# A vision tower on one core: retention in row pairs, gates on GpSimd, nine experts on VectorE, two-chunk norm statistics, and a new order of the steps

## The chip, the core and the metric

The kernel runs on one core of a Trainium2 chip. TensorE (PE in the profile) multiplies matrices and writes PSUM; VectorE (DVE) and ScalarE (ACT) read PSUM and SBUF, GpSimd (POOL) works on SBUF; SyncE (SP) issues every DMA. The metric is the device time of one execution in microseconds (us).

## The reference

```python
h = tok(x)          # per pixel qkv, windows of 4x4 (shifted), 8 heads of 8, softmax, projection
h = concatenate([cls_tok, h], axis=1)              # 1 + 56*56 tokens of 64 channels, 4 images
n = layernorm(h)
Q, K, V = rope(n @ W_Q), rope(n @ W_K), n @ W_V
h = h + ((Q @ K.T) * decay_mask) @ V               # retention, GAMMA = 0.96875
n = layernorm(h)
g = n @ gate_w + gate_b                            # 16 experts, top 2, softmax of the two
moe = sum over the two of w * (relu(n @ w1[e] + b1[e]) @ w2[e] + b2[e])
y = h + layernorm(n + moe) * gamma + beta
```

All data is float32. The kernel computes every expert for every token and multiplies the hidden rows by gates that are zero for all but two experts.

## The kernel before, in words

The tokens are cut into 28 blocks of 448 tokens (8 image rows of one image) and a block 0 for the class token. A block is four chunks of 112 tokens. Each block passes the same stages, spread over about five slots of time, so that five blocks are under way at once: window attention (`w_...` functions: projection to q and k, projection to v, scores, softmax, values, output projection), retention (`r_...`: norm, q and k with their rotation, v, scores, state, near and far output), the gate (second norm, logits, top 2, gates) and the experts (`e_...`: up, relu times gate, down, fold of the two halves, third norm, store).

The order of the work on each engine is written out: a slot has 128 steps, and the tables `PE_AT`, `ACT_AT`, `DVE_AT`, `POOL_AT` and `SP_AT` give each stage of a block its step (a step above 128 means a later slot). Every engine runs its own list in order and stops at the first instruction whose semaphore has not come; so does SP's queue. `BANK` says in which of five PSUM banks a stage writes, and `free(...)` waits for the reader of what was there.

Points that the change touches:

- Retention. `r_rotate` leaves q of all four chunks in rows 0 to 63 of `qk_rot` and k in rows 64 to 127. `r_move_k` copies k down to `k_t`, rows 0 to 63. So the scores (L625), the transposes of k (L628) and the far output (L666) all contract over rows 0 to 63 of the array, one chunk after the other. The state products (L640) have 64 output columns and all write rows 0 to 63 of their bank.
- The fold. The down products of even and odd experts gather in the two halves of `down`; `e_total` copies them to `total`, PE transposes it (L752, four transposes), and VectorE adds the two halves and the residual in two instructions (L1228, L1229).
- The norms. `norm_stats` makes four bn_stats and four bn_aggr; GpSimd's `inverse_root` makes the shift and the scale; ScalarE applies them (L867).
- The gates. VectorE finds top values and their places; GpSimd makes the two weights, one of its three instructions a power of -1 (L1338); VectorE makes the gate matrix in four instructions (`r_gates`, L1203 to L1206); PE transposes it (L698); ScalarE copies it out, SP stores it to `gates_hbm` and spreads it to all partitions as `gate_rows`, four experts a transfer.
- The experts. Odd experts: relu on ScalarE (L940), product with the gate row on GpSimd (L1355). Even experts: both in one VectorE instruction (L1218). The up products alternate between two banks, so expert e + 2 waits until e was taken.
- v of window attention. VectorE finishes `v_tok`, SP stores it to `v_hbm` (L411) and reads it back by head as `v_heads` with eight transfers (L422); the value products (L547) need them.

## Time and profile before

| | |
|---|---|
| median of 3 runs | 856.0 us (850.01, 856.0, 860.01) |
| profiled execution | 861.68 us, span 859.9 us |
| mean granted TensorE clock | 0.955 of full |
| busy: PE, POOL, DVE, ACT | 92%, 72%, 67%, 60% of the span |
| DMA | 130.8 MB, mean 152 GB/s |

Busy shares are means over the whole span; the chain of waits and the idle time ahead of an instruction tell which engine the others wait for. PE's matmuls overlap one another, so that the cost of one is read from the distance between starts, not from its own length. In the timelines a row is a group of equal instructions in sequence: start, length of the group, engine, line, operation and operands, count, and in brackets the idle time of that engine ahead of it with what ended it ("issue" where the profile shows nothing that ended it).

### The profile page before, as it was taken

The numbers are of one execution on the slowest core, as the hardware profiler recorded it, in microseconds if no ns is written. First come the engines' busy times: TensorE is split into PE (matmuls) and PEld (weight loads), VectorE is DVE, ScalarE is ACT, GpSimd is POOL, SyncE is SP. The second block draws the span as 40 slices with busy tenths as digits, with TensorE's granted clock in tenths as the row PEclk, the third lists the DMA queues.
The fourth block names the chain that finished last, engine by engine and source line by source line (L and its number), as shares of the span: only waits on it lengthen the run. The fifth ranks groups of instructions, "written<-read, shape, count | busy, mean of one in ns | idle before, by whom it ended". The sixth has DMA issues, their size and how long they took to land.

```text
span 859.9 us, 21071 instructions
## 1 busy us (share of the span) xinstructions
PE 791.4 (92%) x6723; PEld 569.9 (66%) x6723; DVE 572.6 (67%) x2023; ACT 516.0 (60%) x1141; POOL 620.5 (72%) x914
## 2 busy tenths in 40 slices
PE   1698999999999999999999998999999999999884
PEld 1587877667776677766777666666776667776442
DVE  3434477774787777867777675677777777787641
ACT  2325366764676676766666665666767667665342
POOL 3324478776888877888778885778788787887574
PEclk9975699998999999999999998999999999999998
DMA  2514455655456555565545644565445665455440
GB/s 68 130 30 93 150 175 142 207 157 179 121 183 202 160 161 142 161 202 160 175 132 156 203 157 108 151 182 179 154 125 185 171 190 160 120 169 179 178 179 11
DMA packets 153133, 130.82 MB, mean 152 GB/s; under 512 B 126657, under 2 KB 137409, under 8 KB 152897
## 3 DMA queue, kind: packets, MB, share of 16 engines
q1 hardware_dynamic: 153024, 129.49, 50.1%
q8 instruction: 55, 0.90, 0.4%
q14 instruction: 54, 0.43, 0.1%
HBM read 118.97 MB, written 7.26 MB: 147 GB/s over the span
## 4 chain that ended last, share of the span: by engine, by line
PE 77%; ACT 8%; issue 4%; POOL 2%; DVE 2%; ACTq 0%; POOLq 0%; DVEq 0%
PE up L731 21%; PE down L738 16%; PE bank L547 6%; ACT xn L867 5%; PE bank L568 3%; PE bank L625 3%; PE bank L515 3%; PE bank L594 3%; PE bank L666 3%; PE bank L560 3%; PE bank L656 3%; ACT hidden L940 2%; PE bank L640 2%; PE bank L698 2%; PE bank L689 2%
## 5 line engine op out<-in xcount | busy, mean ns | idle before, releaser
L1355 POOL TENSOR_TENSOR hidden<-hidden,gate_rows 128x448 f32<-128x448 f32 (+1 forms) x232 | 258.1, 1123 | 68.2 <-ACT hidden L940 67.7
L1218 DVE SCALAR_TENSOR_TENSOR hidden<-up,up_bias_neg,gate_rows 128x448 f32<-128x448 f32 (+1 forms) x232 | 154.7, 667 | 72.2 <-PE up L731 70.9
L731 PE MATMUL up<-x_split,up_wh 128*128 128x448 f32 (+1 forms) x464 | 195.3, 421 | 5.2 <-DVE hidden L1218 3.5
L940 ACT ACTIVATE hidden<-up,packed_experts 128x448 f32<-128x448 f32 (+1 forms) x232 | 143.7, 619 | 80.3 <-PE up L731 79.0
L738 PE MATMUL down<-hidden,packed_experts 128*64 128x448 f32 (+1 forms) x928 | 190.8, 543 | 0.4 <-POOL hidden L1355 0.4
L731 PE MATMUL up<-x_split,up_wl 128*128 128x448 f32 (+1 forms) x464 | 172.8, 372 | 0.0
L731 PEld LDWEIGHTS up<-x_split,up_wh 128*128 128x128 f32 x464 | 90.4, 195 | 57.7 <-issue 41.5
L738 PEld LDWEIGHTS down<-hidden,packed_experts 128*64 128x64 f32 x928 | 59.2, 138 | 86.5 <-issue 81.8
L1318 POOL TENSOR_TENSOR mean_neg<-mean_var,minus_one 112x4 f32<-112x4 f32 (+1 forms) x87 | 17.6, 202 | 108.3 <-DVE mean_var L1087 108.2
L731 PEld LDWEIGHTS up<-x_split,up_wl 128*128 128x128 f32 x464 | 91.0, 196 | 3.6
L1320 POOL TENSOR_TENSOR rstd<-var_eps,half_power 112x4 f32<-112x4 f32 (+1 forms) x87 | 88.0, 1012 | 6.8
L547 PEld LDWEIGHTS bank<-probs_t,v_heads 128*64 128x64 f32 x1568 | 54.7, 153 | 17.4 <-issue 16.7
L547 PE MATMUL bank<-probs_t,v_heads 128*64 128x16 f32 x1568 | 57.2, 219 | 8.7 <-issue 8.3
L932 ACT ACTIVATE gates_split<-bank 32x448 fp32r<-32x448 f32 (+1 forms) x29 | 15.2, 524 | 70.8 <-PE down L738 70.8
L1056 DVE TENSOR_TENSOR v_tok<-bank,v_tok 112x256 f32<-112x256 f32 x28 | 11.9, 424 | 65.7 <-ACT v_tok L831 65.7
L851 ACT ACTIVATE att_t<-bank,packed_window 64x224 f32<-64x224 f32 x56 | 24.9, 444 | 39.1 <-PE bank L547 38.4
L867 ACT ACTIVATE xn<-h,shift,rstd 112x128 f32<-112x128 f32 x113 | 46.3, 479 | 2.4 <-POOL shift L1321 2.3
L946 ACT ACTIVATE total<-down 128x448 f32<-128x448 f32 (+1 forms) x29 | 15.5, 534 | 53.5 <-PE down L738 53.5
L867 ACT ACTIVATE x<-h,shift,rstd 112x128 f32<-112x128 f32 x113 | 46.6, 483 | 1.3 <-POOL shift L1321 1.1
L1141 DVE SCALAR_TENSOR_TENSOR state<-state,bank 64x64 f32<-64x64 f32 x108 | 22.9, 212 | 36.1 <-PE bank L640 33.2
L867 ACT ACTIVATE normed<-res,shift,rstd 112x64 f32<-112x64 f32 x113 | 40.3, 428 | 6.7 <-POOL shift L1321 6.7
L515 PE MATMUL bank<-k_heads,q_zero 128*32 128x128 f32 x896 | 33.4, 295 | 9.9 <-DMA k_heads<-k_sb 7.6
(143 smaller groups left out, 1612.2 us busy)
## 6 DMA issues: line engine op xcount, KB each, us to landing
gate_rows<-gates_hbm SPq DMA_DIRECT2D x112, 896.0 KB, 5.4
x_in<-in_x SPq DMA_DIRECT2D x56, 112.0 KB, 2.7
k_heads<-k_sb SPq DMA_DIRECT2D x224, 14.0 KB, 2.3
v_heads<-v_hbm SPq DMA_DIRECT2D x224, 14.0 KB, 2.6
v_hbm<-v_tok SPq DMA_DIRECT2D x28, 112.0 KB, 6.2
rotary<-in_rotary SPq DMA_DIRECT2D x7, 448.0 KB, 3.9
out_y<-h SPq DMA_DIRECT2D x28, 112.0 KB, 2.1
packed_experts<-in_experts SPq DMA_DIRECT2D x1, 1640.0 KB, 9.1
```

Of the source, the lines that this page charges most:

```text
L515: last = mm(out[32 * c:32 * c + 32, g * 128:(g + 1) * 128], q_zero[:, p].rearrange("p w q -> p (w q)"), k_heads[:, :, p], start=True, stop ...
L547: last = mm(out, v_heads[:, k, 2 * odd + wr].rearrange("p h d -> p (h d)"), probs_t[:, col:col + QUERIES], start=True, stop=True)
L560: last = mm(out[0:CT, c * EMB:(c + 1) * EMB], att_t[:, c * CT:(c + 1) * CT], out_w[:], start=True, stop=True)
L568: last = pe.transpose(out[:, c * CT:(c + 1) * CT], src[:, c].rearrange("p a n -> p (a n)"), ident[0:CT, 0:CT])
L594: last = mm(out[:, 0:width(n)], r_w[s][:, 2 * k:2 * k + 2].rearrange("p a b -> p (a b)"), xn_split[:, 0:width(n)], start=(s == 0), stop=(s ...
L731: last = mm(up_ps[e % 2][:, 0:width(n)], up_w[s][:, e], x2_split[n % 2][:, 0:width(n)], start=(s == 0), stop=(s == 1))
L738: last = mm(down_ps[64 * half:64 * half + 64, 0:width(n)], down_w[:, e], hidden[:, (EXPERTS * n + e) % HIDDEN_BUFS, 0:width(n)], start=Fal ...
L867: last = A(out[:, c], broadcast(src[:, c], 1, 2) if twice else src[:, c], ACT.Identity, bias=shift[k][:, c:c + 1], scale=rstd[k][:, c:c + 1])
L940: A(hidden[:, (EXPERTS * n + e) % HIDDEN_BUFS, 0:width(n)], up_ps[e % 2][:, 0:width(n)], ACT.Relu, bias=up_bias[:, e:e + 1]).then_inc(relu ...
L1218: dve.scalar_tensor_tensor(hidden[:, (EXPERTS * n + e) % HIDDEN_BUFS, 0:w], up_ps[e % 2][:, 0:w], up_bias_neg[:, e:e + 1], gate_rows[:, e, ...
L1320: ch(TT(rstd[k][:, 0:C], var_eps[k][:, 0:C], half_power[:, 0:C], ALU.pow))
L1355: TT(middle, middle, gate_rows[:, e, 0:w], ALU.mult).then_inc(gated_pool, 1)
```

## The change

1. Retention in row pairs. `crossed` takes the place of `k_t`: k of chunks 0 and 1 in rows 0 to 63, q of chunks 2 and 3 in rows 64 to 127 (two ScalarE copies of 224 columns for one of 448). Chunks 0 and 1 now contract over rows 0 to 63, chunks 2 and 3 over rows 64 to 127, in the order 0, 2, 1, 3, and the two sides write different banks ("a" and "b"). The scores, the transposes of k and the far output are made so. State products go to two column halves of one bank. The transposed k lies in the banks of the scores, so ScalarE's copy of it (`r_evac_k`) now waits for VectorE's mask; the mask, the residual and the copy come in two halves each. The state after a block's last chunk goes straight to the first place of the next.
2. The fold is a product with a matrix that adds the halves (`fold_w`), and VectorE adds once.
3. `norm_stats` makes two bn_stats, each over two interleaved chunks, and no bn_aggr. GpSimd scales mean and sum of squares in one instruction.
4. Gates: GpSimd makes 1 + exp, VectorE its reciprocal, GpSimd the gate matrix in five instructions.
5. Relu experts are 1, 3, 5, 7, 9, 11, 13; expert 15 moves to VectorE.
6. All step tables, the banks and the waits for them are new.

The diff, cut to its core (of the step tables one line stands here; the rows below show places of the new order):

```diff
-SP_AT = dict(x=45, k=37, v_out=69, v=95, gates_out=425, gates=(433, 436, 459, 516), store=682)
+SP_AT = dict(x=186, k=185, v_out=229, v=262, gates_out=612, gates=(616, 628, 659, 688), store=832)
-SLOTS_MORE = 5
+SLOTS_MORE = 6
+RELU = (1, 3, 5, 7, 9, 11, 13)
+GATED = tuple(e for e in range(EXPERTS) if e not in RELU)
...
+            def of_chunk(n, c):
+                own, moved = slice(c * CT, (c + 1) * CT), slice((c % 2) * CT, (c % 2 + 1) * CT)
+                if c < 2:
+                    return qk_rot[0:EMB, own], crossed[0:EMB, moved], "a"
+                return crossed[EMB:128, moved], qk_rot[EMB:128, own], "b"
+
+            def order(n):
+                return (0, 2, 1, 3) if n else (0,)
...
-                for c in range(chunks(n)):
-                    cols = slice(c * CT, (c + 1) * CT)
-                    last = mm(out[0:CT, cols], k_t[:, cols], qk_rot[0:EMB, cols], start=True, stop=True)
-                last.then_inc(kq_done, 1)
-                for c in range(chunks(n)):
-                    last = pe.transpose(turned[0:CT, c * EMB:(c + 1) * EMB], k_t[:, c * CT:(c + 1) * CT],
-                                        ident[0:EMB, 0:EMB])
+                for c in order(n):
+                    q, k, side = of_chunk(n, c)
+                    last = mm(bank[BANK["rscores_" + side]][0:CT, (c % 2) * CT:(c % 2 + 1) * CT], k, q, start=True, stop=True)
+                for c in order(n):
+                    q, k, side = of_chunk(n, c)
+                    rows = slice(0, EMB) if c < 2 else slice(EMB, 128)
+                    last = pe.transpose(bank[BANK["rscores_" + side]][0:CT, HALF + (c % 2) * EMB:HALF + (c % 2 + 1) * EMB], k,
+                                        ident[rows, rows])
                 last.then_inc(k_turned, 1)
...
-                for c in range(chunks(n)):
-                    last = mm(out[0:EMB, c * EMB:(c + 1) * EMB], k_dec[0:rows, c], v2[0:rows, c],
-                              start=True, stop=True)
+                for c in order(n):
+                    last = mm(out[64 * (c // 2):64 * (c // 2) + 64, (c % 2) * EMB:(c % 2 + 1) * EMB], k_dec[0:rows, c],
+                              v2[0:rows, c], start=True, stop=True)
...
-                    last = mm(out[0:CT, c * EMB:(c + 1) * EMB], qk_rot[0:EMB, c * CT:(c + 1) * CT],
-                              states(n, c), start=False, stop=(c == CHUNKS - 1))
+                    q, k, side = of_chunk(n, c)
+                    last = mm(bank[BANK["ret_" + side]][0:CT, (c % 2) * EMB:(c % 2 + 1) * EMB], q, before(n, c),
+                              start=False, stop=(c % 2 == 1))
...
-                    last = pe.transpose(out[0:CT, c * 128:(c + 1) * 128], total[:, c * CT:(c + 1) * CT], ident[:])
+                    last = mm(out[0:CT, c * EMB:(c + 1) * EMB], total[:, c * CT:(c + 1) * CT], fold_w[:], start=True, stop=True)
...
             def r_evac_k(n):
-                act.wait_ge(k_turned, n + 1)
+                act.wait_ge(att_ready, n + 1)
...
-                for c in range(chunks(n)):
-                    ins = dve.bn_stats(stats[k][:, c], src[:, c])
-                ins.then_inc(stats_done[k], 1)
-                dve.wait_ge(stats_done[k], n + 1)
+                    pairs = [src[:, c:c + 2].rearrange("p c d -> p d c") for c in range(0, CHUNKS, 2)]
+                for i, pair in enumerate(pairs):
+                    ins = dve.bn_stats(stats[k][:, 2 * i:2 * i + 2].rearrange("p c s -> p (c s)"), pair)
...
+            def r_denominator(n):
...
+                TT(top_den[:, 0:chunks(n)], top_exp[:, 0:chunks(n)], one[:, 0:chunks(n)], ALU.add).then_inc(den_ready, 1)
+
+            def r_gates(n):
+                ch = link(pool, chain_gates, n, 3)
+                pool.wait_ge(one_hot_ready, n + 1)
+                pool.wait_ge(top_inv_ready, n + 1)
...
+                ch(TT(gates_mix[:, 0:C], one_hot[:, 1, 0:C], broadcast(top_exp[:, 0:C], 2, EXPERTS), ALU.mult))
+                ch(TT(gates_mix[:, 0:C], one_hot[:, 0, 0:C], gates_mix[:, 0:C], ALU.add))
+                TT(gates[:, 0:C, 0].bitcast(F32R), gates_mix[:, 0:C], inverse, ALU.mult)
+                ch(TT(gates[:, 0:C, 4], gates_mix[:, 0:C], inverse, ALU.mult))
+                TT(gates[:, 0:C, 1].bitcast(F32R), gates[:, 0:C, 4], gates[:, 0:C, 0], ALU.subtract).then_inc(gates_ready, 1)
```

PE, retention scores of a block. Before, with the value products that follow:

```order
L625 MATMUL bank2<-qk_rot,k_t 112x112 x4
L628 MATMUL bank3<-packed_window,k_t 112x64 x4
L731 MATMUL up0<-x2_split0,up_wh 128x448
L731 MATMUL up0<-x2_split0,up_wl 128x448
L731 MATMUL up1<-x2_split0,up_wh 128x448
L731 MATMUL up1<-x2_split0,up_wl 128x448
L547 MATMUL bank0<-probs_t,v_heads 64x4x4 x28
L640 MATMUL bank1<-v2,k_dec 64x64 x4
```

With the change (L634 scores, L638 transposes, L557 output projection):

```order
L634 MATMUL bank2<-qk_rot,crossed 112x112
L634 MATMUL bank1<-crossed,qk_rot 112x112
L634 MATMUL bank2<-qk_rot,crossed 112x112
L634 MATMUL bank1<-crossed,qk_rot 112x112
L638 MATMUL bank2<-packed_window,crossed 112x64
L638 MATMUL bank1<-packed_window,qk_rot 112x64
L638 MATMUL bank2<-packed_window,crossed 112x64
L638 MATMUL bank1<-packed_window,qk_rot 112x64
L557 MATMUL bank3<-packed_window,att_t 112x64 x4
```

The four products and four transposes of one bank have become alternating ones of two banks, on alternating halves of the rows, and their place is now after the value products, right ahead of the output projection.

SP, the transfers of v. Before:

```order
L431 DMA gates_hbm<-gates_t 16x448
L445 DMA out_y<-h 112x4x64
L384 DMA x_in<-in_x 64x448 x2
L439 DMA gate_rows<-gates_hbm 128x1792 x2
L411 DMA v_hbm<-v_tok 112x256
L439 DMA gate_rows<-gates_hbm 128x1792
L422 DMA v_heads<-v_hbm 16x28x8 x8
```

With the change:

```order
L431 DMA gates_hbm<-gates_t 16x448
L411 DMA v_hbm<-v_tok 112x256
L439 DMA gate_rows<-gates_hbm 128x1792 x2
L422 DMA v_heads<-v_hbm 16x28x8 x8
L439 DMA gate_rows<-gates_hbm 128x1792 x2
L406 DMA k_heads<-k_sb 16x224 x8
L384 DMA x_in<-in_x 64x448 x2
L445 DMA out_y<-h 112x4x64
```

The store of v stood behind `out_y`, `x_in` and the first two spreads of the gates (896 KB each in the page's list); it now stands ahead of both spreads and right behind the store of the gates.

ACT, from the copy of the output projection to the norm of the next retention. Before:

```order
L860 ACTIVATE h_0<-bank 112x256 [waits h2_ready,h1_done]
L940 ACTIVATE hidden<-up,packed_experts 128x448 [waits down_done,up_done]
L927 ACTIVATE gates_t<-bank 16x448 [waits gates_stored,gates_turned]
L932 ACTIVATE gates_split<-bank 32x448 [waits down_done]
L831 ACTIVATE v_tok<-bank 112x256 [waits v_stored,v_done]
L940 ACTIVATE hidden<-up,packed_experts 128x448 [waits down_done,up_done]
L867 ACTIVATE xn<-h_0,shift,rstd 112x128 [waits shift_ready0,xn_turned]
L867 ACTIVATE xn<-h_0,shift,rstd 112x128 x3
```

With the change:

```order
L880 ACTIVATE h_1<-bank 112x256 [waits h2_ready,h1_done]
L919 ACTIVATE k_dec<-bank 112x128 [waits state_done,att_ready]
L919 ACTIVATE k_dec<-bank 112x128
L955 ACTIVATE gates_t<-bank 16x448 [waits gates_stored,gates_turned]
L960 ACTIVATE gates_split<-bank 32x448 [waits down_done]
L968 ACTIVATE hidden<-up,packed_experts 128x448 [waits down_done,up_done]
L887 ACTIVATE xn<-h_1,shift,rstd 112x128 [waits shift_ready0,xn_turned]
L887 ACTIVATE xn<-h_1,shift,rstd 112x128 x3
```

`v_tok` has left this piece, and `k_dec` has come in behind `h`. `gates_split` waits for the first down product of the block before; on PE the transposes of the gates stood ahead of that product and stand behind it now.

## Rows read from the trace of the kernel before

**Rows 1.** The page, parts 1, 2 and 4, whole run.

```profile
PE 791.4 (92%) x6723; PEld 569.9 (66%) x6723; DVE 572.6 (67%) x2023; ACT 516.0 (60%) x1141; POOL 620.5 (72%) x914
...
PEclk9975699998999999999999998999999999999998
...
PE 77%; ACT 8%; issue 4%; POOL 2%; DVE 2%; ACTq 0%; POOLq 0%; DVEq 0%
```

**Rows 2.** ACT timeline: start us, us busy, the rest named in the header.

```profile
132.99 0.54 ACT L946 ACTIVATE total<-down 128x448 f32<-128x448 f32 x1 [1.78 <-PE down L738]
...
159.61 0.54 ACT L946 ACTIVATE total<-down 128x448 f32<-128x448 f32 x1 [1.78 <-PE down L738]
...
734.89 0.54 ACT L946 ACTIVATE total<-down 128x448 f32<-128x448 f32 x1 [1.78 <-PE down L738]
```

**Rows 3.** PE timeline of one block in the steady part, 402 to 425 us.

```profile
402.51 2.48 PE L738 MATMUL down<-hidden,packed_experts 128*64 128x448 f32 x12
404.91 0.56 PE L689 MATMUL bank<-gate_w,x_split 128*112 128x32 f32 x4
...
406.23 0.60 PE L752 MATMUL bank<-packed_window,total 128*112 128x128 f32 x4
406.58 0.60 PE L605 MATMUL bank<-rv_w,xn_split 128*112 128x128 f32 x4
...
408.42 1.03 PE L625 MATMUL bank<-qk_rot,k_t 64*112 64x112 f32 x8
409.29 0.38 PE L628 MATMUL bank<-packed_window,k_t 64*112 64x64 f32 x4
409.61 0.47 PE L731 MATMUL up<-x_split,up_wh 128*128 128x448 f32 x1
...
410.95 1.81 PE L547 MATMUL bank<-probs_t,v_heads 128*64 128x16 f32 x56 [0.26 <-issue]
412.57 0.66 PE L640 MATMUL bank<-v,k_dec 112*64 112x64 f32 x8
413.16 0.47 PE L731 MATMUL up<-x_split,up_wh 128*128 128x448 f32 x1
...
414.50 0.91 PE L656 MATMUL bank<-v,att 112*112 112x64 f32 x8
415.24 0.95 PE L560 MATMUL bank<-packed_window,att_t 65*112 65x64 f32 x8
...
417.00 1.00 PE L666 MATMUL bank<-state,qk_rot 64*112 64x64 f32 x8
417.92 0.58 PE L698 MATMUL bank<-packed_window,gates 112*80 112x112 f32 x4
...
419.66 1.08 PE L515 MATMUL bank<-k_heads,q_zero 128*32 128x128 f32 x32
...
424.60 0.61 PE L568 MATMUL bank<-packed_window,xn 112*128 112x112 f32 x4 [0.44 <-ACT xn L867]
```

**Rows 4.** PE timeline around 194 us.

```profile
194.59 2.84 PE L547 MATMUL bank<-probs_t,v_heads 128*64 128x16 f32 x56 [1.73 <-issue]
```

**Rows 5.** Windows view: us, busy of PE, PEld, DVE, ACT, POOL, PEclk, DMA, GB/s.

```profile
195.00:205.00 10.00, 10.00 (x96) 9.19 (x92) 3.92 (x19) 3.86 (x9) 4.10 (x6) 0.66 0.31 120
```

**Rows 6.** SP timeline around 186 us: issue of v's two transfers.

```profile
178.22 0.32 SPq L411 DMA_DIRECT2D v_hbm<-v_tok  x1
...
186.45 5.86 SPq L422 DMA_DIRECT2D v_heads<-v_hbm  x8
```

**Rows 7.** The page, part 6, DMA issues: KB each, us to landing.

```profile
v_hbm<-v_tok SPq DMA_DIRECT2D x28, 112.0 KB, 6.2
```

**Rows 8.** Groups by line and form: busy us, mean ns of one.

```profile
L1355 POOL TENSOR_TENSOR hidden<-hidden,gate_rows 128x448 f32<-128x448 f32 x224 | 254.7, 1148 | 59.8 <-ACT hidden L940 59.3 <-issue 0.2
...
L1204 DVE TENSOR_TENSOR gates<-gates_a 112x64 f32<-112x64 f32 x28 | 26.6, 951 | 1.0
...
L1364 POOL TENSOR_TENSOR h<-normed,packed_experts 112x64 f32<-112x64 f32 x1 | 0.3, 320 | 0.0
```

More of the change, by code:

```diff
@@ L40 @@
 STEPS = 128
-PE_AT = dict(qk=30, v=84, scores=96, probs=175, values=(179, 180), out=198, xn=243, rqk=263, rv=296,
-             rscores=304, state=309, near=325, far=334, x2=400, gate=411, turned=465, open=578, up=(529, 540,
-             553, 558, 561, 562, 566, 576, 583, 584, 597, 600, 619, 626, 645, 646), down=(614, 615, 616, 635,
-             638, 658, 665, 666), fold=677)
-ACT_AT = dict(x=6, k=31, q=23, v=71, exp=142, probs=157, values=166, out=190, norm1=204, xn=231, move_k=275,
-              kt=288, rv=286, norm2=365, x2=397, exp_gate=412, gates=450, relu=(529, 537, 546, 551, 576, 587,
-              589, 635), total=655, norm3=686)
@@ L48 @@
-DVE_AT = dict(v=58, rv=284, softmax=61, normalise=92, stats1=174, xn=191, rotate=197, mask=253, state=289,
-              residual=309, stats2=316, x2=333, top=353, ids=414, gates=426, gated=(479, 497, 541, 548, 557,
-              569, 574, 580), added=615, stats3=634)
-POOL_AT = dict(x=0, shift=100, normalise=142, root1=181, rotate=260, root2=348, base=468, diff=403, weights=413,
-               gated=(536, 537, 553, 554, 589, 619, 620, 638), root3=678, finish=683)
-SP_AT = dict(x=45, k=37, v_out=69, v=95, gates_out=425, gates=(433, 436, 459, 516), store=682)
@@ L54 @@
-BANK = dict(qk=4, v=3, scores=0, probs=0, values=0, out=3, xn=2, rq=3, rk=4, rv=1, state=1, ret=2, x2=0, gate=3,
-            turned=4, fold=2, kt=3, rscores=2)
-SLOTS_MORE = 5
-RELU_EVERY = 2
-RELU_EXPERTS = EXPERTS // RELU_EVERY
-DVE_EXPERTS = EXPERTS - RELU_EXPERTS
+PE_AT = dict(qk=192, v=227, scores=266, probs=348, values=(364, 365), out=379, xn=407, rqk=428, rv=431,
+             rscores=502, state=520, near=523, far=531, x2=567, gate=608, turned=644, open=714, up=(671, 686,
+             696, 701, 717, 720, 741, 743, 753, 757, 769, 770, 780, 786, 789, 792), down=(750, 751, 773, 788,
+             797, 798, 819, 820), fold=835)
@@ new lines @@
+ACT_AT = dict(x=162, k=175, q=190, v=236, exp=292, probs=311, values=336, out=372, norm1=395, xn=419,
+              move_k=450, kt=504, rv=425, norm2=549, x2=556, exp_gate=591, gates=640, relu=(678, 686, 692, 703,
+              749, 773, 785), total=811, norm3=851)
+DVE_AT = dict(v=224, rv=440, softmax=236, normalise=269, stats1=347, xn=396, rotate=400, mask=473, state=489,
+              residual=507, stats2=520, x2=536, top=576, ids=588, inverse=590, gated=(654, 663, 676, 715, 722,
+              734, 755, 778, 779), added=803, stats3=808)
@@ new lines @@
+POOL_AT = dict(x=167, shift=208, normalise=297, root1=325, rotate=429, root2=509, base=642, diff=560,
+               denominator=566, gates=575, gated=(682, 683, 701, 713, 715, 728, 766), root3=815, finish=835)
+SP_AT = dict(x=186, k=185, v_out=229, v=262, gates_out=612, gates=(616, 628, 659, 688), store=832)
+BANK = dict(qk=2, v=4, scores=1, probs=0, values=0, out=3, xn=0, rq=0, rk=3, rv=1, state=3, ret_a=2, x2=4,
+            gate=3, turned=0, fold=3, rscores_a=2, rscores_b=1, ret_b=0)
+SLOTS_MORE = 6
@@ L93, in relu_expert @@
 def relu_expert(e):
[L95 removed]
+    return e in RELU
 def build_tower(nc, I, y, v_hbm, gates_hbm):
@@ L190, in build_tower @@
         k_dec = sb("k_dec", [CT, CHUNKS, EMB])
-        state = [sb(f"state{i}", [EMB, CHUNKS, EMB]) for i in range(2)]
+        state = [sb(f"state{i}", [128, 2, EMB]) for i in range(2)]
         state_cls = sb("state_cls", [EMB, EMB])
@@ L322, in due, with before @@
                 yield n
-        def states(n, c):
-            if c:
-                return state[n % 2][:, c - 1]
-            return state_cls[:] if (n - 1) % BLOCKS == 0 else state[(n - 1) % 2][:, CHUNKS - 1]
+        def before(n, c):
+            if c == 0 and (n - 1) % BLOCKS == 0:
+                return state_cls[:]
+            return state[n % 2][64 * (c // 2):64 * (c // 2) + 64, c % 2]
         def link(eng, s, n, per):
@@ L975, in slot @@
                     for k in range(RELU_EXPERTS):
-                        for n in at(ACT_AT["relu"][k]): e_relu(n, RELU_EVERY * k + RELU_EVERY - 1)
+                        for n in at(ACT_AT["relu"][k]): e_relu(n, RELU[k])
                     for n in at(ACT_AT["total"]): e_total(n)
```

278 lines of the change are left out of this document (149 added, 129 removed).

## The prediction, made blind

> **What bounds the kernel now.** I read the page first. TensorE is busy 92% of the span, GpSimd 72%, and the chain of waits runs through TensorE for 77% of it [rows 1]. So a microsecond taken from another engine is worth nothing by itself; it counts where it shortens TensorE's list or ends a wait of TensorE. Second, the ScalarE timeline: the copy of `down` happens once a block. From 132.99 to 159.61 us a block takes 26.62 us, and most blocks do. From 132.99 to 734.89 us there are 22 blocks, so at this pace 585.6 us, but 601.9 passed [rows 2]: 16.3 us are lost in a few bad blocks. Third, TensorE's own timeline of one block [rows 3], where distances between starts give the cost of a stage. Fourth, one of the bad blocks: ahead of the value products TensorE stood 1.73 us, and then 56 products took 2.84 us [rows 4], against 1.81 us in an ordinary block [rows 3]; over the ten microseconds from 195 us the granted clock is 0.66 [rows 5], a mixture of the lower level (1.2 GHz) and the full one (2.4 GHz). So a stall there costs itself and then a piece of slow clock. What it waited for is named "issue", but the list of SP says it: v was stored at 178.22 us, its read-back could be issued only at 186.45 us, and that took 5.86 us, up to 192.31 us, before the last piece had even travelled [rows 6]. The value products started at 194.59 us. The store has a median of 6.2 us to landing for 112 KB [rows 7]; here 8.2 us passed.
>
> **Retention on TensorE.** Per block: scores 408.42 to 409.29, 0.87 us; transposes of k to 409.61, 0.32; state 412.57 to 413.16, 0.59; far output 417.00 to 417.92, 0.92 [rows 3]. All run one after the other on one half of the rows or columns. The trace has no pair on two row halves. The nearest rows are pairs on column groups: the window scores, 32 products with 128 moving columns on four column groups, take 1.08 us, 34 ns each, and the values, 56 products on two column groups, 1.62 us from start to start, 29 ns each; the state products, whose weights have the same 64 columns but which lie in one group, take 74 ns each [rows 3]. Groups of columns thus do run beside each other. Bounds for the row pairs: nothing gained (0.87 + 0.32 + 0.92) and one half. I take slightly more than one half, since the window rows are nearer to it: 0.48, 0.21 and 0.50, a gain of 0.39 + 0.11 + 0.42 = 0.92 us. For the state products, which become a column pair as in the rows just read, 0.59 to 0.35, a gain of 0.24; bounds 0 and 0.30.
>
> The far products show a price of 115 ns each with only 64 moving columns, the scores 109 ns with 112, the state 74 ns with 112 rows but 64 weight columns [rows 3]. What they share is the number of weight columns, so it seems to be the weight load that sets the pace. The Trainium skill says the same (TensorE: Matmul & The Clock Gate, on why there is a separate load: its time goes with the column count, and the row count doesn't matter). If two row halves have to take turns on that path, pairs bring nothing; that is a rival below. Against it the skill's TensorEngine Tiling (Array Packing), key properties, holds that different tiles can load weights and multiply in parallel; by that the gain is the full half. No run so far shows either for rows.
>
> **The fold.** Four transposes take 0.35 us (406.23 to 406.58). Four real float32 products of 112 weight columns and 64 moving ones are what the near output does in eight instructions: 414.50 to 415.24, 0.74 us [rows 3]. So the fold adds 0.39 us to TensorE; bounds 0.3 and 0.5. The VectorE instruction that it saves lies beside TensorE's work.
>
> TensorE's list thus changes by -0.92 - 0.24 + 0.39 = -0.77 us a block, over 28 blocks -21.6 us. Every other product stays.
>
> **Waits of TensorE.** Once a block TensorE stands 0.44 us ahead of the transposes of `xn`, for ScalarE's last norm instruction [rows 3]. ScalarE made the norms late because in its list they stood behind `gates_split`, which waited for a down product. In the new list that product comes before the transposes of the gates, so the wait is gone, but TensorE now reaches `xn` sooner after the output projection: the distance was 9.4 us (415.24 to 424.60) and is now 0.76 for the projection, five experts' up products at 0.45 (six products of 448 columns fill 413.16 to 414.50), transposes of the gates 0.35, two pairs of down products at 0.80 (402.51 to 404.91 holds three), state 0.35, window scores 1.0, near 0.74 and far output 0.5, together 7.6 us [rows 3]. In these 7.6 us lie the copy, the norm statistics, GpSimd's gates, finish and root, and four norm instructions. I count half of the 0.44 us: 28 x 0.22 = -6 us; bounds -12 and 0.
>
> The bad blocks: the store of v now stands ahead of the two 896 KB spreads of the gates and not behind them, and value products come a whole block and a little after the v product, where they came some 19 us after it. v is no longer the last to come. Of 16.3 us I take back 14; bounds -16.3 and -4, since the cause of a stall is read from two rows and the later position of the k transfers is new.
>
> **Work beside TensorE, costed at nothing.** GpSimd loses one expert (1.15 us [rows 8]) and the power of -1 and gets five instructions of 64 columns, 0.32 us each by its only row of that size [rows 8], 1.6 us together; its share stays near 70%. VectorE takes one expert more, but loses twelve bn_aggr and half of the bn_stats, one fold sum and four gate instructions, one of them 0.95 us [rows 8]. ScalarE loses a relu and gets the second halves of two copies. All three have a quarter or more of the span free [rows 1], and that is their cover; it ends where one of their chains stands between two products of TensorE. The tightest are two. From the gate product to the transposes of the gates TensorE had 13.0 us of work (404.91 to 417.92). Now it has the gate and v at 0.4 each, six experts' up products at 0.45, the values 1.6, two pairs of down products 1.6, retention scores and transposes 0.7 and the projection 0.76, 8.2 us [rows 3], while I put the chain (top values, exp, 1 + exp, reciprocal, one expert on GpSimd of 1.15 us, five gate instructions of 1.6) at about 7. And the copy of k now waits for the mask, with 2.8 us of TensorE's work between the transposes of k and the state and some 2 us of chain. Both fit, with little over.
>
> **The sum.** From the profiled execution, 861.7 us (span 859.9): 861.7 - 21.6 - 6 - 14 = 820.1 us. This execution lies 5.7 us above the median of 856.0, which is about one bad block more, and the forecast has few bad blocks, so I take nothing off for that. **820 us** it is, 4% under the median. Filling and draining hold the same stages at the same distances (the first step moves by 162, the fold by 158), so I let them be. With the bounds over 28 blocks: row pairs -29.5 to 0, state -8 to 0, fold +8 to +14, `xn` -12 to 0, stalls -16 to -4. All good ends together give 804 us, all bad ends 872; the lighter chains in the filling stage may bring another microsecond, so the lower end is 803.
>
> **Rivals.**
> 1. Row pairs take turns at the weight load. The 0.92 us don't come: 820 + 26 = 846 us. For it: weight columns seem to set the pace. Against it: column groups overlap their loads. 15%, about half of it just under the bound of 1%.
> 2. Nearly all holds, but one of the short chains (gates, `xn`, mask to state) stops TensorE by 0.5 to 1.2 us a block: 820 + 14 to 34 = 834 to 854 us. 12%.
> 3. Slower: GpSimd's five gate instructions cost what the VectorE one did, 0.95 us [rows 8], and not 0.32: the chain gets 3.1 us longer, 10.1 us against 8.2, and TensorE waits 1.9 us a block at the transposes of the gates. 820 + 53 = 873 us, and more if the clock falls behind each wait as it did at 195 us [rows 5]. It decides from a wait of 1.6 us a block on. Against it: small GpSimd instructions are cheap in this trace, and the slow VectorE one has a cause that I don't know. 8%.
> 4. More than forecast: the full half for the pairs, no wait at `xn`, no bad block and a quicker filling: under 803 us. 7%.
>
> **Chances.** The forecast, 803 to 833 us, has 58%. A measurement of this kernel can tell about 1% from no change, so faster means below 847.4 us, slower above 864.6. Faster: 58 + 7 + 8 (of rival 1) + 9 (of rival 2) = 82%. Same: 7 + 3 = 10%, slower 8%. The range 803 to 850 us leaves out rival 4, rival 3 and the upper end of 2.
>
> **What would show it.** In the changed kernel: ordinary blocks of 25.3 to 25.7 us; retention scores and transposes together at 0.7 us from start to start, the far output at 0.5, state 0.35, the fold 0.74; no "issue" wait of over 1 us ahead of the value products, and no dip of the granted clock after 120 us. Rival 1 shows as scores and far output at 0.8 us or more; rivals 2 and 3 as a new idle time of TensorE ahead of the transposes of the gates or of `xn` or ahead of the state products. The prediction is wrong if the blocks are not shorter, or if they are and the time went into filling and draining.

## The result: 790.4 us, faster by 7.7%, beyond the range

The changed kernel takes 790.43 us (median of 4 runs, 785.34 to 794.97), the kernel before 857.75 us (4 runs): a ratio of 0.923, 95% interval 0.914 to 0.932. The forecast was 820 us, its range 803 to 850. The direction and most of the mechanisms held; the size did not. Most of what is missing lies in the filling and the draining, which the forecast took as unchanged.

The profiled execution took 793.38 us (span 791.6), against 861.68 before: 68.3 us less. Its page, busy time, clock and chain, answers to [rows 1]:

```profile
PE 747.7 (94%) x6836; PEld 536.3 (68%) x6836; DVE 499.1 (63%) x1487; ACT 512.7 (65%) x1168; POOL 596.1 (75%) x973
...
PEclk9995799999999999999999999999999999999998
...
PE 89%; POOL 3%; issue 3%; DVE 1%; SPq 1%; ACT 1%; DMA 1%; POOLq 0%; DVEq 0%; ACTq 0%
```

TensorE now carries 89% of the chain, ScalarE no longer shows. The copy of `down`, once a block (ScalarE timeline, as in [rows 2]):

```profile
121.26 0.55 ACT L974 ACTIVATE total<-down 128x448 f32<-128x448 f32 x1 [1.11 <-PE down L757]
...
677.86 0.55 ACT L974 ACTIVATE total<-down 128x448 f32<-128x448 f32 x1 [1.11 <-PE down L757]
```

There are 22 blocks between 121.26 and 677.86 us, 25.30 us each, and each took just that. Before it was 26.62 us in most blocks and 27.36 on average. The 68.3 us divide by these rows into three: 11.7 us in the filling (121.26 against 132.99 us), 45.3 us in the 22 middle blocks (601.9 to 556.6), 11.3 us after them. Of the middle, 22 x 1.32 = 29.0 us is pace, and 16.3 us is the stalls, all of them. These are two single executions; the filling is the part that differs most from one execution to the next (see experiment 8).

TensorE's timeline of one block, to be held against [rows 3]:

```profile
401.12 0.91 PE L772 MATMUL bank<-fold_w,total 128*112 128x64 f32 x8
401.84 0.45 PE L740 MATMUL down<-gates_split,b_wh 128*128 128x448 f32 x1
...
409.60 0.35 PE L634 MATMUL bank<-qk_rot,crossed 64*112 64x112 f32 x1
409.60 0.35 PE L634 MATMUL bank<-crossed,qk_rot 64*112 64x112 f32 x1
...
410.29 1.00 PE L557 MATMUL bank<-packed_window,att_t 65*112 65x64 f32 x8
...
413.27 0.40 PE L654 MATMUL bank<-v,k_dec 112*64 112x64 f32 x8
413.60 1.08 PE L508 MATMUL bank<-k_heads,q_zero 128*32 128x128 f32 x32
...
416.41 0.31 PE L683 MATMUL bank<-state_cls,qk_rot 64*112 64x64 f32 x1
...
416.95 0.97 PE L757 MATMUL down<-hidden,packed_experts 128*64 128x448 f32 x4
...
418.36 0.55 PE L565 MATMUL bank<-packed_window,xn 112*128 112x112 f32 x4
```

Scores and transposes of retention take 0.69 us from start to start (1.19 before), two at a time, one from each row half; the state 0.33 (0.59), the far output 0.54 (0.92), the fold 0.72 (0.35). Ahead of `xn` at 418.36 us no wait is left; in the 22 middle blocks TensorE's timeline shows no wait at all.

SP's timeline of the same block, and the transfers' landing, against [rows 6, 7]:

```profile
413.50 0.96 SPq L411 DMA_DIRECT2D v_hbm<-v_tok  x1
...
416.27 6.79 SPq L422 DMA_DIRECT2D v_heads<-v_hbm  x8
```

```profile
v_heads<-v_hbm SPq DMA_DIRECT2D x224, 14.0 KB, 4.4
v_hbm<-v_tok SPq DMA_DIRECT2D x28, 112.0 KB, 2.4
```

The store of v lands in 2.4 us and not in 6.2. `v_heads` lands in 4.4 us, since it now travels behind the spreads of the gates, but it has time.

The new gate instructions on GpSimd (groups by line: total, then mean ns):

```profile
L1383 POOL TENSOR_TENSOR gates_mix<-one_hot,gates_mix 112x64 f32<-112x64 f32 x28 | 9.1, 323 | 2.2
...
L1382 POOL TENSOR_TENSOR gates_mix<-one_hot,top_exp 112x64 f32<-112x64 f32 x28 | 8.2, 294 | 0.0
```

0.29 to 0.32 us each, as the one row of that size in [rows 8] had said. Rival 3 is out.

### The profile page after: what moved, and what is told of

The parts are those of the page before. It is cut to its first block, busy times and chain, and to the rows that moved or that the text cites. A ratio compares the mean times of both kernels' runs of the same rounds, so it can differ in the third digit from the quotient of the medians.

```text
span 791.6 us, 20903 instructions
## 1 busy us (share of the span) xinstructions
PE 747.7 (94%) x6836; PEld 536.3 (68%) x6836; DVE 499.1 (63%) x1487; ACT 512.7 (65%) x1168; POOL 596.1 (75%) x973
## 4 chain that ended last, share of the span: by engine, by line
PE 89%; POOL 3%; issue 3%; DVE 1%; SPq 1%; ACT 1%; DMA 1%; POOLq 0%; DVEq 0%; ACTq 0%
PE up L750 25%; PE down L757 23%; PE bank L544 6%; PE bank L508 4%; PE bank L557 3%; PE bank L565 3%; PE bank L672 3%; PE bank L598 3%; PE bank L772 3%; PE bank L634 2%; PE bank L683 2%; PE down L740 2%; PE bank L485 2%; PE bank L522 1%; PE bank L495 1%
## 5 line engine op out<-in xcount | busy, mean ns | idle before, releaser
L1255 DVE SCALAR_TENSOR_TENSOR hidden<-up,up_bias_neg,gate_rows 128x448 f32<-128x448 f32 (+1 forms) x261 | 174.2, 668 | 150.6 <-PE up L750 141.5
L1402 POOL TENSOR_TENSOR hidden<-hidden,gate_rows 128x448 f32<-128x448 f32 (+1 forms) x203 | 225.4, 1118 | 51.7 <-ACT hidden L968 49.8
L757 PE MATMUL down<-hidden,packed_experts 128*64 128x448 f32 (+1 forms) x928 | 201.8, 546 | 0.0
L750 PE MATMUL up<-x_split,up_wh 128*128 128x448 f32 (+1 forms) x464 | 189.4, 408 | 1.4 <-DVE hidden L1255 1.1
L968 ACT ACTIVATE hidden<-up,packed_experts 128x448 f32<-128x448 f32 (+1 forms) x203 | 126.0, 621 | 87.1 <-PE up L750 83.6
L750 PEld LDWEIGHTS up<-x_split,up_wh 128*128 128x128 f32 x464 | 89.2, 192 | 68.3 <-issue 58.1
L757 PEld LDWEIGHTS down<-hidden,packed_experts 128*64 128x64 f32 x928 | 54.0, 137 | 59.1 <-issue 45.8
L1354 POOL TENSOR_TENSOR moments<-stats,moment_scale 112x8 f32<-112x8 f32 (+1 forms) x87 | 17.9, 205 | 51.9 <-DVE stats L1116 51.8
L1329 POOL TENSOR_TENSOR shifted<-logits,row_max 128x512 f32<-128x512 f32 x28 | 30.8, 1099 | 18.7 <-DVE row_max L1097 18.7
L900 ACT ACTIVATE xn_split<-bank 128x448 fp32r<-128x448 f32 (+1 forms) x29 | 15.5, 535 | 41.9 <-PE bank L565 41.9
L1116 DVE BATCH_NORM_STATS2 stats<-h 112x6 f32<-112x128 f32 x114 | 28.2, 288 | 22.0 <-ACT h L880 21.0
```

Source lines behind the costliest of these rows:

```text
L750: last = mm(up_ps[e % 2][:, 0:width(n)], up_w[s][:, e], x2_split[n % 2][:, 0:width(n)], start=(s == 0), stop=(s == 1))
L757: last = mm(down_ps[64 * half:64 * half + 64, 0:width(n)], down_w[:, e], hidden[:, (EXPERTS * n + e) % HIDDEN_BUFS, 0:width(n)], start=Fal ...
L968: A(hidden[:, (EXPERTS * n + e) % HIDDEN_BUFS, 0:width(n)], up_ps[e % 2][:, 0:width(n)], ACT.Relu, bias=up_bias[:, e:e + 1]).then_inc(relu ...
L1116: ins = dve.bn_stats(stats[k][:, 2 * i:2 * i + 2].rearrange("p c s -> p (c s)"), pair)
L1255: dve.scalar_tensor_tensor(hidden[:, (EXPERTS * n + e) % HIDDEN_BUFS, 0:w], up_ps[e % 2][:, 0:w], up_bias_neg[:, e:e + 1], gate_rows[:, e, ...
L1329: TT(shifted[:], logits[:], broadcast(row_max[:], 3, QUERIES), ALU.subtract).then_inc(shifted_ready, 1)
```

## The experiments

All times below are medians of four runs where nothing else is said. The kernel before, timed beside them, had medians of 849 to 853 us, against 857.75 beside the changed kernel, and the changed kernel was not timed again with them. So totals of different experiments compare to some microseconds only, and the sizes of effects are taken from blocks, which repeat to about 0.01 us, where that is possible.

**1. Another order of the row pairs.**

```diff
-                return (0, 2, 1, 3) if n else (0,)
+                return (0, 1, 2, 3) if n else (0,)
```

> The changed kernel with its retention products issued in the order of chunks 0, 1, 2, 3 and not 0, 2, 1, 3: the same instructions, banks and rows, but neighbours no longer lie on different row halves (or, for the state, column halves). Theory: pairs run side by side, which made scores, transposes and far output 1.0 us a block cheaper and the state 0.26. Then this kernel loses most of it, 0.7 to 1.1 us a block, 20 to 30 us: 810 to 820 us against 790. Rival: the gain of the changed kernel is its new order and the pairs bring little: 790 to 795 us.

791.3 us, blocks of 25.36 us. This seems to speak for the rival, but the timeline of TensorE says that it was no test:

```profile
410.26 0.35 PE L634 MATMUL bank<-qk_rot,crossed 64*112 64x112 f32 x1
410.28 0.35 PE L634 MATMUL bank<-crossed,qk_rot 64*112 64x112 f32 x1
410.45 0.26 PE L634 MATMUL bank<-qk_rot,crossed 64*112 64x112 f32 x1
410.46 0.26 PE L634 MATMUL bank<-crossed,qk_rot 64*112 64x112 f32 x1
```

The list holds all products of chunks 0 and 1 first, and still the first product of chunk 2 (`crossed,qk_rot`) starts 20 ns after the first of chunk 0. TensorE brought the two halves together by itself. Scores and transposes took 0.70 us (410.26 to 410.96), as with the order by hand. The 0.06 us that a block got longer are in the state products, whose pairs lie on column halves: 0.39 us (413.94 to 414.33) against 0.33. Both theory and rival were untested for the row pairs; the next experiment takes its place.

**2. All retention products on one row half.** Chunks 2 and 3 read rows 0 to 63, where other data lies, so their results are of no use; number, sizes, banks and waits stay.

```diff
-                return crossed[EMB:128, moved], qk_rot[EMB:128, own], "b"
+                return qk_rot[0:EMB, own], crossed[0:EMB, moved], "b"
...
-                    rows = slice(0, EMB) if c < 2 else slice(EMB, 128)
+                    rows = slice(0, EMB)
...
-                    last = mm(bank[BANK["ret_" + side]][0:CT, (c % 2) * EMB:(c % 2 + 1) * EMB], q, before(n, c),
+                    last = mm(bank[BANK["ret_" + side]][0:CT, (c % 2) * EMB:(c % 2 + 1) * EMB], q, before(n, c % 2),
```

> The changed kernel with all retention scores, transposes of k and far products on rows 0 to 63 of the array (chunks 2 and 3 read what lies there, so these products are of wrong data; number, sizes, banks and waits of the instructions are as in the changed kernel; the state stays a column pair). The kernel with the sequential order showed that TensorE brings products of the two row halves together even when they are not neighbours in its list, so only this takes the pairs apart. Theory: scores 0.45, transposes 0.15, far output 0.45 us more a block, blocks of 26.3 us in place of 25.3, +25 to +30 us: 815 to 820 us. Rival: the new order has room enough elsewhere and the pairs bring less than half of that: under 803 us.

816.8 us, blocks of 26.19 us. In its timeline, scores, transposes of k and the output projection, then the first of the two groups of the far output (the down products behind it start at 430.30 us):

```profile
422.06 1.03 PE L634 MATMUL bank<-qk_rot,crossed 64*112 64x112 f32 x8
422.93 0.38 PE L638 MATMUL bank<-packed_window,crossed 64*112 64x64 f32 x4
423.25 1.00 PE L557 MATMUL bank<-packed_window,att_t 65*112 65x64 f32 x8
...
429.38 0.60 PE L683 MATMUL bank<-state_cls,qk_rot 64*112 64x64 f32 x4
```

0.87, 0.32 and 0.92 us, the figures of [rows 3] to the hundredth. So the row pairs are worth 0.89 us a block, 25 us over 28 blocks.

**3. The fold of before in the changed kernel.**

```diff
-                    last = mm(out[0:CT, c * EMB:(c + 1) * EMB], total[:, c * CT:(c + 1) * CT], fold_w[:], start=True, stop=True)
+                    last = pe.transpose(out[0:CT, c * 128:(c + 1) * 128], total[:, c * CT:(c + 1) * CT], ident[:])
```

with the two additions on VectorE as before.

> The changed kernel with the fold of before: four transposes on TensorE and two additions on VectorE. Theory: TensorE is the bound, VectorE has room: 0.36 us a block less on TensorE, 28 blocks, -10 us: about 780 us. Rival: the second addition makes the chain to the third norm longer and something waits for it: 790 us or more.

783.7 us, blocks of 24.93 us: 0.37 us a block less, with VectorE's second addition hidden. Of the parts of the change that were taken back one by one, the fold by matmul is the only one that costs time.

**4. gates_split behind the norm, in the kernel before.** `r_evac_gates` is cut in two, and its second half takes step 462 of ScalarE's table:

```diff
+                    for n in at(462): r_split_gates(n)
```

> The kernel before with one ScalarE instruction moved: gates_split, which waits for a down product, comes behind the norm of the next retention and not ahead of it (v_tok comes sooner by this too). Theory: the wait of 0.44 us a block at xn goes (-12 us), and v starts 2 us sooner, so that most stalls ahead of the value products go with their slow clock (-10 to -16 us): about 830 us against 857. Rival: the wait at xn is set by the norm chain itself: about 850 us, and stalls as before.

852.2 us (ten runs, 843 to 869), no gain, and yet both of the theory's halves can be read apart. Ordinary blocks took 25.96 us and not 26.62. The wait at `xn` is gone. It is worth 0.66 us by this and not the 0.44 us of idle time that the timeline puts there (the reason is told where the prediction is judged). The profiled execution is one of the longer of the ten (862.2 us), so it shows more stalls than most have. In it, seven of the 24 blocks up to 760 us took 28.8 us or more; one of them on TensorE:

```profile
192.44 3.00 PE L547 MATMUL bank<-probs_t,v_heads 128*64 128x16 f32 x56 [1.83 <-issue]
```

and in SP's queue ahead of it:

```profile
174.84 0.99 SPq L439 DMA_DIRECT2D gate_rows<-gates_hbm  x2
175.89 0.42 SPq L411 DMA_DIRECT2D v_hbm<-v_tok  x1
...
184.41 6.28 SPq L422 DMA_DIRECT2D v_heads<-v_hbm  x8
```

v_tok was there sooner, but the store (175.89 us) was issued right behind two spreads of the gates, and v could be read back only 8.5 us later. TensorE, faster now, reached the value products first. The gain was handed back as stalls with their slow clock: the mean clock was 0.926 to 0.959 over the ten runs, against 0.949 to 0.965 for the kernel before beside them.

**5. The store of v ahead of the gate spreads, in the kernel before.**

```diff
-SP_AT = dict(x=45, k=37, v_out=69,
+SP_AT = dict(x=45, k=37, v_out=48,
```

> The kernel before with one step of SP's table changed: the store of v stands ahead of out_y, x_in... no later than the first spreads of the gates (896 KB each), and not behind them. Theory: the store lands in some 2.4 us and not in 6.2, the value products no longer wait for v's read-back, no stalls: 857 - 12 to 16, about 843 us. Rival: the stalls have another cause, or the gates, now issued later, stop the experts: 857 us or more.

865.1 us, ratio 1.020 (1.011 to 1.030): slower. The second rival of this run, the gates issued later, is borne out in SP's queue (SP timeline):

```profile
422.06 0.33 SPq L431 DMA_DIRECT2D gates_hbm<-gates_t  x1
...
425.93 0.31 SPq L411 DMA_DIRECT2D v_hbm<-v_tok  x1
426.35 0.87 SPq L439 DMA_DIRECT2D gate_rows<-gates_hbm  x2
```

SP waits for `v_tok`, whose copy ScalarE makes at 425.09 us, behind `gates_split`. So the first spread of the gates comes 4.3 us after their store; in the kernel before it comes 2.1 us after it (419.10 and 421.21 us). Past the filling, waits of 0.9 to 1.1 us ahead of the value products remain in six blocks. How the later gates make the whole longer is not shown: the profiled execution (860.0 us) is no longer than that of the kernel before (861.7).

**6. Both.** Experiments 4 and 5 together.

> The kernel before with both edits, gates_split behind the norm on ScalarE and the store of v ahead of the gate spreads on SP. Each alone brought nothing: the first made blocks of 25.96 us in place of 26.62 but more stalls ahead of the value products, the second held SP's queue until v_tok was there. Together v_tok is there when SP comes to its store. Theory: blocks of 25.96 us and few stalls: 850 - 15 to 30, 820 to 835 us. Rival: v_heads, whose eight small transfers now travel behind two spreads of 896 KB, come as late as before: 845 us or more, stalls ahead of the value products as in the kernel with gates_split moved.

831.8 us, ratio 0.978 (0.970 to 0.986), 21 us less; blocks of 25.96 us and, past the filling, none over 27.0: the 22 middle blocks hold 2.5 us of stalls and not 16.3. Two moved instructions, neither of use alone, are worth a third of the whole gain.

**7. The store of v behind the spreads, in the changed kernel** (`v_out=229` to `v_out=245`).

> The changed kernel with the store of v behind the first two spreads of the gates in SP's list, as before the change. Theory: the stalls of before went because the value products now come a block and more after the v product, so a store that lands 4 us later is hidden: 790 us, no dip of the clock. Rival: the place of the store in the queue was what counted: stalls come back, up to 16 us: 795 to 806 us.

805.4 us, 15 more. The rival holds. The transfers' landing:

```profile
v_heads<-v_hbm SPq DMA_DIRECT2D x224, 14.0 KB, 2.4
v_hbm<-v_tok SPq DMA_DIRECT2D x28, 112.0 KB, 6.1
```

The store again takes 6.1 us. Most blocks still took 25.30 us, but after 100 us seven waits of 0.45 to 1.7 us came back ahead of the value products, and two ahead of the window scores, of 1.8 and 0.4 us. The longer of these, at 139 us, has a low stretch of the clock behind it, and its block took 30.23 us: 4.9 of the 12.3 us by which the profiled execution is longer. Window scores wait for `k_heads`, whose transfers landed in 4.1 us and not in 2.3, so not all of the loss came by way of v. The later place of the value products alone does not carry the store behind 1.8 MB of spreads.

**8. The norm statistics of before in the changed kernel** (four bn_stats and four bn_aggr a norm).

> The changed kernel with the norm statistics of before (four bn_stats and four bn_aggr per norm, nothing else changed): about 1.6 us more of VectorE a block and each norm chain some 0.5 us longer. Theory: it lies beside TensorE: 790 to 793 us. Rival: the shorter norm chain is what took away the wait of TensorE at xn: +12 us, 802 us, with a wait at the transposes of xn again.

791.9 us, blocks of 25.28 us. In the blocks the new statistics are worth nothing; VectorE had the room. Behind the 22 middle blocks they are worth a little: from the 24th copy of `down` to the last the profiled execution took 106.1 us, the changed kernel 103.6. The medians don't show these 2.5 us, since this profiled execution happened to fill quicker: its clock was low for 10 us of the filling and not for 31, and its second copy of `down` came at 113.81 us and not at 121.26. Four runs of the changed kernel spread in the same way (mean clock 0.972 to 0.989).

**9. Eight experts each** (expert 15 back on ScalarE and GpSimd, one step for each in the tables).

> The changed kernel with expert 15 back on ScalarE and GpSimd (8 and 8). GpSimd gets 1.1 us a block more, VectorE 0.7 less. Theory: no engine but TensorE is near its bound: 788 to 794 us. Rival: GpSimd (75% busy) then holds up gates or gated rows and TensorE waits, 0.3 us a block or more: 800 us and above.

802.8 us, the median of three runs (793.5 to 805.3); a fourth took 3,926 us, for a reason that nothing here shows, and is left out. Blocks of 25.62 us. The rival's size is right, its mechanism is not. In the middle blocks TensorE waits for nothing of GpSimd; the new waits are these (waits view: engine, instruction, what it waited for: us, times, longest):

```profile
DVE xn_split L1128 <- ACT xn_split L900: 44.1, 27, 1.7
...
PEld bank L598 <- DVE xn_split L1128: 19.1, 27, 5.3
```

In the changed kernel the second of them has 8.6 us in 4 waits. With one relu more, ScalarE makes its part of `xn_split` late, VectorE's part waits for that, and TensorE's weight load for the retention projection waits for both, now in every block. The ninth expert on VectorE is worth 0.32 us a block, 9 us. Whether another step for this relu would have avoided the wait was not tried.

**10. Idle products in early waits, changed kernel.** Before the scores of block 1 (24), of block 2 (10) and the retention projection of block 1 (20), TensorE multiplies the identity by itself into the unused `down` bank.

> The changed kernel with idle products on TensorE (identity by identity into the unused down bank, results never read) in three waits of the filling stage: 24 ahead of the scores of block 1, 10 ahead of those of block 2, 20 ahead of the retention projection of block 1. Theory: about 20 us of the gain over the kernel before is a shorter stretch at the lower clock in the filling stage and no low stretches later; the low stretch that is left (30.7 us from about 58 us on) follows TensorE's idle time ahead of it, so with less idle time it gets shorter or goes: -5 to -15 us, 775 to 785 us. Rival: the clock falls all the same: 790 us or a little more for the products.

792.6 us: the rival. TensorE reached the full clock earlier and then fell back twice, to low stretches of 17 and 34 us by the trace. The mean clock of 0.964 does not compare with the others, since in this trace the record of the clock begins earlier (last section).

**11. Idle products where the clock had just risen, with the fold of before.** Seven places between 40 and 70 us (2 to 10 products each), such as

```diff
+                if n == 2 and wr == 0:
+                    keep_warm(4, up_ps[0])
```

> The changed kernel with the fold of before (781 to 784 us) and, in seven waits of TensorE between 40 and 70 us, a few idle products (2 to 10, identity by identity into banks that are free then). In the two best of all profiled fillings the clock fell for 10 us only, in the others for 27 to 31 us, always after a stretch in which TensorE was busy 60% of the time. Theory: with these waits filled the clock stays up: -10 to -15 us, about 770 us. Rival: as with the idle products tried earlier, it falls all the same: 780 to 786 us.

771.85 us (770.73 to 774.03), ratio to the kernel before 0.906 (0.899 to 0.912): 12 us under experiment 3, 18.6 under the changed kernel. All of the 12 us lie in the filling: the second copy of `down` comes at 108.57 us and not at 120.16 as in experiment 3, and from there on the two take the same 661.5 us. The expectation speaks of 60% busy ahead of each fall. In the traces kept here TensorE was busy for between 2.0 us (the kernel before) and 3.5 us (experiment 2) of the four ahead of the fall, so 60% is no fixed figure. The clock of the filling is seen in the windows view (us, busy of PE, PEld, DVE, ACT, POOL, granted clock, DMA share, GB/s). The kernel before:

```profile
44.00:60.00 16.00, 14.01 (x129) 12.36 (x127) 5.91 (x22) 5.47 (x13) 3.70 (x7) 0.74 0.14 38
60.00:76.00 16.00, 13.23 (x82) 11.42 (x82) 9.28 (x38) 7.55 (x19) 8.00 (x15) 0.50 0.30 70
76.00:92.00 16.00, 16.00 (x124) 15.21 (x124) 6.11 (x32) 5.72 (x15) 3.41 (x10) 0.50 0.27 56
92.00:108.00 16.00, 14.50 (x111) 11.93 (x110) 8.17 (x23) 7.78 (x20) 9.11 (x16) 0.66 0.65 201
```

the changed kernel:

```profile
44.00:60.00 16.00, 12.33 (x137) 11.07 (x137) 7.90 (x28) 6.99 (x19) 6.84 (x17) 0.96 0.08 26
60.00:76.00 16.00, 13.99 (x90) 12.95 (x91) 7.60 (x19) 8.50 (x20) 7.60 (x13) 0.50 0.56 118
76.00:92.00 16.00, 16.00 (x173) 14.35 (x173) 7.23 (x34) 8.09 (x22) 5.38 (x15) 0.58 0.23 70
```

experiment 11:

```profile
44.00:60.00 16.00, 15.07 (x212) 13.43 (x213) 9.35 (x31) 8.69 (x24) 7.39 (x18) 1.00 0.13 38
60.00:76.00 16.00, 15.22 (x214) 14.10 (x212) 11.30 (x44) 11.87 (x31) 10.68 (x23) 1.00 0.50 110
76.00:92.00 16.00, 15.97 (x170) 12.76 (x161) 12.04 (x40) 13.19 (x31) 13.54 (x25) 1.00 0.82 250
```

Before, the clock was low from 52 to 97 us and again from 100 to 107; in the changed kernel from 59 to 90; here not at all. Mean clocks of the whole span: 0.955, 0.977, 0.997.

## Why the prediction was off

**Row pairs: right.** 0.92 us forecast, 0.89 by experiment 2. The half that I took from column groups held for row halves. (One of the rows it came from was misread: 34 ns a window score is the group's length by 32; by starts it is 1.01 us, 32 ns each. Nothing hangs on it.) The trace of the changed kernel has pairs of 64x112 weight loads, and pairs of products, that start within 10 ns of each other. The sentence of the Trainium skill that was weighed there, of TensorEngine Tiling (Array Packing), key properties, that different tiles can load weights and multiply in parallel, agrees with this trace. Rival 1 is out. The state: 0.24 forecast, 0.26 found.

**Fold: right.** +0.39 forecast, 0.37 by both the timeline and experiment 3.

**The wait at `xn`: mis-sized.** I counted 0.22 us, half of the idle time of 0.44, and all of it went. The norm chain that I feared to be too long had its 7.6 us with room; experiment 4 shows in the old kernel that moving `gates_split` alone ends the wait. It also shows that the wait was worth 0.66 us and not 0.44. Before, from start to start:

```profile
423.80 0.37 PE L731 MATMUL up<-x_split,up_wl 128*128 128x448 f32 x1
424.60 0.61 PE L568 MATMUL bank<-packed_window,xn 112*128 112x112 f32 x4 [0.44 <-ACT xn L867]
```

and in experiment 4:

```profile
428.68 0.36 PE L731 MATMUL up<-x_split,up_wl 128*128 128x448 f32 x1
428.88 0.55 PE L568 MATMUL bank<-packed_window,xn 112*128 112x112 f32 x4
```

It is 0.80 us against 0.20 up to the transposes, and 0.54 against 0.48 from them to the next products (at 425.14 and 429.36 us): 0.66 us in all. The idle time counts only from the end of the product before, and that product is 0.37 us long in the record where the next can start 0.20 us after it. The forecast's pace was 0.99 us a block and the measured one is 1.32, over 22 blocks 7.3 us that the forecast lacked. The wait would give 0.44 us a block more and not 0.33; the rest went into small things on TensorE that were not taken apart, such as the transposes of the gates, 0.48 us against 0.35.

**The stalls: mechanism half right, size a little short.** 14 us forecast, 16.3 gone. I gave two reasons. Experiment 7 shows that the later value products alone are not enough, and experiment 6 that they are not needed: in the old order the store's new place, with `v_tok` ready for it, left 2.5 us of stalls in the 22 blocks.

**Work beside TensorE: right for the kernel as changed, by a margin that I did not see.** In the middle blocks of the changed kernel TensorE waits for no other engine, so nothing was the right cost there. Experiment 8 shows it for the norms. For the gates no run takes them alone. But ScalarE was near TensorE's path at `xn_split`, though busy for only 65% of the span: without the move of expert 15 the new order would lose 9 us (experiment 9). I named gates and mask as the tightest chains, and not this one.

**Filling and draining: the step that failed.** "Filling and draining hold the same stages at the same distances (...), so I let them be": there the forecast has 6 x 0.99 = 6 us, and the traces have 23, 11.7 at the start and 11.3 at the end. These 17 us are the largest part of the 26.7 us by which the forecast misses the profiled execution; 7.3 are the pace and 2.3 the stalls. The term was put at nothing because the stages are the same; what differed is how fast the clock let them run at the start, and how long TensorE waited in them at the end. Two things lie in it. First the clock: between 44 and 108 us the two windows views above differ by the low stretch. If TensorE sets the pace, a mean clock of c costs (1 - c) of the span: 0.045 x 860 = 39 us before, 0.023 x 792 = 18 after, an estimate from the clocks of the two profiled runs; 20 us of the 68 are slow clock. By the lengths of the low stretches in the traces, at half speed each costing half of itself, about 8.5 us are the three behind stalls of the middle blocks, 1.7 one at 800 us, in the draining, and 10 the filling (51 us low against 31). TensorE's waits do not explain the start: up to the second copy of `down` those of 0.1 us and more add up to 31.5 us before and 31.8 us now. Experiment 11 shows that the remaining low stretch is worth 12 us and can be taken away. Second the end: TensorE's waits of 0.1 us and more behind the 22 middle blocks add up to 9.1 us before and to 3.1 now, 6.0 of the 11.3 us. The largest stood here (timeline, idle time in brackets):

```profile
798.83 0.67 PE L698 MATMUL bank<-packed_window,gates 112*80 112x112 f32 x4 [2.84 <-DVE gates L1206]
...
821.16 0.48 PE L731 MATMUL up<-x_split,up_wh 128*128 128x448 f32 x1 [1.19 <-ACT hidden L940]
```

and now:

```profile
736.61 0.58 PE L717 MATMUL bank<-packed_window,gates 112*80 112x112 f32 x4 [0.64 <-POOL gates L1386]
```

The 2.84 us ahead of the transposes of the gates were waits for VectorE's gate chain, in the last slots, where less of the experts' work stands ahead; with the gates on GpSimd that wait is 0.64 us. That the gates on GpSimd are worth some microseconds at the end is likely by these rows, but no run changes them alone; of the norm statistics 2.5 us at the end are shown (experiment 8). Why the filling of the changed kernel holds the full clock from 52 to 59 us where the one before holds it for 3 us was not taken apart, and it stays open. Part of it can be chance: in the changed kernel's own runs the mean clock varied between 0.972 and 0.989, with 794.97 and 785.34 us.

Rival 4, under 803 us, was what happened, by most of its own list: no wait at `xn`, no bad block, a quicker filling; only the full half for the pairs, 1.06 us, did not come. I gave it 7%. Its parts were perhaps not independent, since one order without waits can bring all of them at once; no run tests that.

## What to carry to other kernels

Where a kernel is bound by one engine, add up three things and not one: the engine's list, its waits, and the slow clock that the waits leave behind, in the filling and the draining too, where in this kernel both were larger. A wait on TensorE is worth more than its length where the clock falls behind it. Two order edits can each be worth nothing and together 21 us, since the first moves the wait to the place that the second mends; test them together before dropping either.

## What the runs showed of the hardware

- TensorE does not keep products of different row halves in the order of its list. With chunks 0, 1, 2, 3 in sequence, products of chunks 0 and 2 started 20 ns apart (experiment 1). The statement ahead of the prediction that every engine runs its own list in order does not hold for TensorE to the single product. Interleaving by hand brought nothing for the row pairs and 0.06 us a block for the column pairs of the state.
- The granted clock reads 1.00 in about the first 50 us of these traces, but the durations there are those of half speed. The 56 value products, by the timeline of the changed kernel:

```profile
25.93 3.18 PE L544 MATMUL bank<-probs_t,v_heads 128*64 128x16 f32 x56 [0.36 <-DMA v_heads<-v_hbm]
...
53.96 1.81 PE L544 MATMUL bank<-probs_t,v_heads 128*64 128x16 f32 x56 [0.80 <-ACT probs_t L864]
```

3.18 us and 1.81 us for the same work. The record seems to begin only with the first change of the clock: in experiment 10, where TensorE got to the full clock at about 14 us, the granted clock from 21 to 38 us reads 0.51. Read durations at the start of a trace.
- Idle products can hold the clock up or not, by place. 54 of them before 47 us brought nothing (a low stretch of 34 us followed, after 55 us), 33 between 40 and 64 us, most of them with the clock just risen, took away the low stretch (mean clock 0.997).
- A store of 112 KB issued behind two spreads of 896 KB lands in 6.2 us, ahead of them in 2.4 us (medians, kernel before and changed kernel); the 14 KB transfers that then stand behind the spreads go from 2.6 to 4.4 us.
